# Attention maxima moved on chip without a stop in memory, and turned four slots later

## What was changed

The parts no longer pass through a tensor in memory: three transfers, one for each part, go from VectorE's tile (32 partitions of 128 values) to one row each of q's tile. The store, the wait for it and the load fall away, and the semaphore `nm_in` counts 48 in place of 16; the tile of parts is free again when `nm_in` says so. A unit's first plain score stands in slot 20 in place of 16 of the unit two before, so that 44 tiles in place of 48 lie ahead of the first exponential, and the turn of the maxima and the three parts stand in slots 21, 22 and 23 in place of 17, 18 and 19.

```diff
         def scores_at(p, s):
-            u, n = (p + 1, 16 + s) if s < 16 else (p + 2, s - 16)
+            u, n = (p + 1, 12 + s) if s < 20 else (p + 2, s - 20)
             return (u, n) if 0 <= u < NU else None

-        NFOUR = 44
+        NFOUR = 40
...
                     e.wait_ge(nm_ok, u + 1)
                     if u >= 2:
-                        e.wait_ge(nm_in[(u - 2) % 3], 16 * ((u - 2) // 3 + 1))
-                    e.dma_start(max_dram[u % 2].rearrange("c r t -> r c t"), nm_parts[0:NSC]).then_inc(nm_sent, 16)
-                    e.wait_ge(nm_sent, 16 * (u + 1))
+                        e.wait_ge(nm_in[(u - 2) % 3], 48 * ((u - 2) // 3 + 1))
                     if u >= 3:
                         e.wait_ge(st_pe, NSC * (u - 2))
-                    e.dma_start(qp[u % 3][NROW:NROW + 3, :, :],
-                                max_dram[u % 2].rearrange("c (h r) t -> c h (r t)", h=HU)).then_inc(nm_in[u % 3], 16)
+                    for c in range(3):
+                        e.dma_start(qp[u % 3][NROW + c:NROW + c + 1, :, :].rearrange("c h (r t) -> c (h r) t", r=NT),
+                                    nm_parts[0:NSC, c, :]).then_inc(nm_in[u % 3], 16)
...
             def minus(u):
                 e.wait_ge(max_pe, used.n + 1)
                 if u > 0:
-                    e.wait_ge(nm_sent, 16 * u)
+                    e.wait_ge(nm_in[(u - 1) % 3], 48 * ((u - 1) // 3 + 1))
...
-                    if s == 17 and 0 <= p + 1 < NU:
+                    if s == 21 and 0 <= p + 1 < NU:
                         minus(p + 1)
                     if s == 17 and not odd and gate:
                         spread_end(1, g_var)
-                    if s == 17 and p == -1:
+                    if s == 21 and p == -1:
                         minus_part(0, 1)
                         minus_part(0, 2)
-                    if s in (18, 19) and 0 < p + 1 < NU:
-                        minus_part(p + 1, s - 17)
+                    if s in (22, 23) and 0 < p + 1 < NU:
+                        minus_part(p + 1, s - 21)
...
                 if s == 0:
-                    e.wait_ge(nm_in[u % 3], 16 * (u // 3 + 1))
+                    e.wait_ge(nm_in[u % 3], 48 * (u // 3 + 1))
...
-                    if s == 17 and 0 <= p + 1 < NU:
+                    if s == 21 and 0 <= p + 1 < NU:
                         max_turn(p + 1)
```

## What the kernel has to compute

```python
x = x + attn_a(_layernorm(x))      # layernorm, Mamba mixer, layernorm, two-layer FFN; x is 8 x 512 x 256
x = x + ffn(_layernorm(x))         # gated recurrence over the 8 batches, then tanh of a product
x = x + attn_b(_layernorm(x))      # attention, below
x = x + ffn(_layernorm(x))

def attn_b(x, w_att_val, wv_w, wv_b, out_w, out_b):     # 16 heads of 16
    x_h = x.reshape(b, t, h, d).transpose(0, 2, 1, 3)
    xw = jnp.einsum('bhtd,hde->bhte', x_h, w_att_val)
    att = jnp.einsum('bhte,bhse->bhts', xw, x_h) / jnp.sqrt(d)
    att = jax.nn.softmax(att, axis=-1)
    vx = (x @ wv_w.T + wv_b) in heads
    o = jnp.einsum('bhts,bhsd->bhtd', att, vx)
    return o.transpose(0, 2, 1, 3).reshape(b, t, e) @ out_w.T + out_b
```

## Baseline

| | |
|---|---|
| time, median of 3 | 1515.91 us |
| the profiled execution: its time, its span | 1515.18 us, 1513.4 us |
| TensorE busy | 1366.0 us (90%) |
| VectorE busy | 1127.2 us (74%) |
| ScalarE busy | 861.5 us (57%) |
| GpSimd busy | 642.4 us (42%) |
| the maxima, L1469 | 512 of 686 ns, 343.2 us |
| plain scores, L2007 / shifted ones, L2022 | 512 of 400 ns / 512 of 385 ns |
| parts to memory, back into q's rows | 16 transfers of 24 KB each way |

### Profiler output for the unedited kernel

One profiled execution on the slowest core, in us unless ns is written; L12 is line 12 of the kernel. 1 busy time (PEld: TensorE's weight loads), 2 busy tenths in 40 slices (PEclk: granted clock), 3 DMA queues, 4 the chain that ended last, 5 costly groups with the idle time before them and its releaser, 6 DMA issues.

```text
span 1513.4 us, 17340 instructions
## 1 busy us (share of the span) xinstructions
PE 1366.0 (90%) x5574; PEld 665.2 (44%) x5574; DVE 1127.2 (74%) x1810; ACT 861.5 (57%) x1494; POOL 642.4 (42%) x386
## 2 busy tenths in 40 slices
PE   6427799999999998999878899999999999999998
PEld 2103445455555545455432344444435454444444
DVE  4889888989999898941288887777868677777235
ACT  6656776777677673531225656556465656555633
POOL 2596969796969684822133222122131312100000
PEclk9757999999999999999968999999999999999999
DMA  4843343444352534112073433333331432330145
GB/s 138 287 145 113 126 154 127 140 138 140 112 155 93 173 115 138 28 42 70 0 188 92 92 79 91 76 88 85 72 97 46 102 83 59 70 70 3 39 142 168
DMA packets 94106, 158.04 MB, mean 104 GB/s; under 512 B 8720, under 2 KB 74832, under 8 KB 91088
## 3 DMA queue, kind: packets, MB, share of 16 engines
q1 hardware_dynamic: 94016, 156.94, 35.6%
HBM read 110.91 MB, written 46.01 MB: 104 GB/s over the span
## 4 chain that ended last, share of the span: by engine, by line
PE 62%; DVE 15%; issue 10%; POOL 6%; ACT 5%; DMA 2%; SPq 0%; POOLq 0%; ACTq 0%; DVEq 0%
PE psum L1071 23%; PE psum L2099 8%; PE psum L2033 7%; PE psum L2007 6%; PE psum L2022 5%; DVE mx L1469 5%; PE psum L1975 4%; DVE psum L567 3%; PE psum L1123 2%; POOL hb L1004 2%; PE psum L1096 1%; DVE middle L550 1%; DVE stats L1445 1%; ACT back L797 1%; PE psum L2194 1%
## 5 line engine op out<-in xcount | busy, mean ns | idle before, releaser
L1725 ACT ACTIVATE pw<-psum 128x512 f32<-128x512 f32 x512 | 302.0, 598 | 272.9 <-PE psum L2022 269.9
L1469 DVE TENSOR_REDUCE mx<-psum 128x1 f32<-128x512 f32 x512 | 343.2, 686 | 144.8 <-PE psum L2007 143.7
L1004 POOL TENSOR_TENSOR hb<-ddb,bcb 128x1024 f32<-128x1024 f32 x127 | 296.8, 2360 | 68.1 <-DVE middle L550 54.0
L567 DVE TENSOR_TENSOR_SCAN psum<-psum,hb 128x512 f32<-128x512 f32 x224 | 261.6, 1213 | 22.9 <-POOL hb L1004 13.7
L2007 PE MATMUL psum<-kp,qp 96*128 96x512 bf16 x512 | 202.6, 400 | 22.6 <-DVE mx L1469 18.6
L793 ACT ACTIVATE psum<-ddb,A_neg 128x512 f32<-128x512 f32 x256 | 165.4, 682 | 83.8 <-DVE hb L570 67.1
L2022 PE MATMUL psum<-qp,kp 99*128 99x512 bf16 x512 | 196.6, 385 | 5.3 <-ACT pw L1725 4.6
L1904 POOL TENSOR_TENSOR rstd<-rstd,neg_half 128x4 f32<-128x4 f32 x15 | 15.3, 1018 | 402.1 <-DVE rstd L1454 402.1
L570 DVE TENSOR_TENSOR hb<-psum,bcb 128x1024 f32<-128x1024 f32 x112 | 137.2, 1225 | 3.9
L2033 PE MATMUL psum<-pw,v_sb 128*32 128x512 f32 x1024 | 124.9, 605 | 0.5 <-ACT pw L1725 0.5
L1071 PE MATMUL psum<-back,w 128*128 128x512 f32 x256 | 114.9, 600 | 4.0 <-ACT back L809 1.9
(11 more groups left out here) (217 smaller groups left out, 2087.2 us busy)
## 6 DMA issues: line engine op xcount, KB each, us to landing
ddb<-dd SPq DMA_DIRECT2D x64, 512.0 KB, 6.5
bcb<-bc SPq DMA_DIRECT2D x32, 512.0 KB, 6.7
parts<-parts_sb SPq DMA_DIRECT2D x96, 128.0 KB
qp<-parts SPq DMA_DIRECT2D x30, 256.0 KB, 7.6
dd<-dd_out SPq DMA_DIRECT2D x7, 1024.0 KB, 5.2
kp<-parts SPq DMA_DIRECT2D x15, 384.0 KB, 4.5
x_back<-x_dram SPq DMA_DIRECT2D x9, 512.0 KB, 8.0
qp<-parts SPq DMA_DIRECT2D x34, 128.0 KB, 6.1
```

The costliest lines, as they stand in the source:

```text
L567: e.tensor_tensor_scan(to[:, g, :], a[:, g, :], h[:, g, :], 0.0, ALU.mult, ALU.add).then_inc(scan_ok, 1)
L1004: e.tensor_tensor(hb[n % NHB], ddb[k % NSLOT][:, 1:2, :].to_broadcast([P, 2, L]), bcb[q][:, 0, :, :], ALU.mult).then_inc(bx_ok, 2 if n == ...
L1469: used.up(e.tensor_reduce(mx[u % 2][:, n:n + 1], score_bank(used.n), AXIS.X, ALU.max))
L1725: e.activation(pw[n % NPW], bank(5 + n % 2), ACT.Exp, scale=HD ** -0.5).then_inc(exp_ok, 1)
```

## On the chip

About level: a run takes 0.18% less time than it did.

The change makes the kernel 0.18% faster: 1513.76 us against 1516.98 us (medians of 18 runs each), ratio 0.9982, interval 0.9974 to 0.9989. The forecast was 1518.2 us, slower than before.

The account below looks back on a forecast made before the run. Attention was taken as bound by VectorE's maxima before the first exponential, then by TensorE, held only where VectorE's queue runs behind. Terms -2.5, +0.8 and +4 summed to +2.3 us: 1518.2 us predicted, range 1512.5 to 1523.5.

Parts of the forecast that it names:

- Dropping memory brings nothing by itself: Attention stage: the parts' trip through memory isn't on the path; some 11 us of slots remain, far above both trips.
- Four maxima fewer at the start, 2.5 us less: Ahead of the first exponential, VectorE does four maxima fewer at 0.63 us each: 2.5 us less.
- They come back in unit 14 for 0.8 us: The four tiles return in unit 14's slots without scores: at most 1.5 us of TensorE, probably half, +0.8 us.
- the +4 us for the steady units: Turn and parts, about 1.5 us, move into even units' full slots 21 to 23: net +0.7 us in each of six.
- The other outcome that was named, near 1513.5 us: Slack at slot 26 absorbs the moved 1.5 us; only the shorter start and vanished 0.46 us waits count.

## Looking back

### Why the prediction was wrong

The main cause of the outcome is the order of work, not the route: with the new order and the parts still going through memory the kernel was as fast as with the whole change (1514.05 and 1513.76 us), and with the new route alone it was as slow as before (1516.76 beside 1516.51 us). Single profiles show where the order acts. The start of attention, from its first plain score to its first shifted product, became 4.2 us shorter: 2.4 us by four tiles fewer ahead, 1.7 us by one cast that no longer met a GpSimd operation. The steady units 2 to 13, in which the turn of the maxima moved from slot 17 to 21, gave 1.7 us in sum in place of costing 4. The two units ahead of them took 1.7 us of this back, and unit 14 another 1.3. The kernel went from 1516.98 to 1513.76 us (ratio 0.9982), where +2.3 us over the time before had been forecast.

- **"Dropping memory brings nothing by itself" was right.** With the on-chip transfers alone the kernel took 1516.76 us beside 1516.51 for the one before (ratio 1.0003, 0.9994 to 1.0011). With the new order and the parts still going through memory it took 1514.05 us (0.9983). A transfer through memory needed 2.4 us from the store's to the load's issue, and VectorE had over 6 us of maxima left when the store went out.
- **"Four maxima fewer at the start, 2.5 us less" was right.** Two kernels that differ only by the four tiles took 33.51 and 31.08 us from the first score to the first shifted product: 2.43 us.
- **"They come back in unit 14 for 0.8 us" was right in kind**: the same two kernels took 34.99 and 35.93 us in that unit, 0.94 us. A further 0.40 us of that unit comes from the later turn and was in no term.
- **The start lacked a term.** VectorE casts the maxima to bf16 to split them into parts. One of these casts took 2.03 us beside a GpSimd operation, and 0.21 us without. The forecast moved these instructions and never looked at the durations of their one instance at the start. With the turn and the parts alone moved to the later slots the start went from 35.25 to 33.51 us, and VectorE's busy time in it fell by 1.95 us, 1.93 of them in the casts. The Trainium skill, "SBUF — State Buffer", section "Who interferes with whom", says that a cast of VectorE in a mode with two ports and a GpSimd operation exclude each other for the whole of an instruction. The trace agrees in that the later of the two waited: the GpSimd operation started first and ended at 803.12 us, the cast at 803.20. In which mode the cast ran isn't shown.
- **The step that failed is the +4 us for the steady units.** The kernel saved 1.7 us in them instead. Its first half held: in even units the later turn meets the long apply of VectorE (a normalisation of 2.3 us), and TensorE's waits went from 0.46 and 0.42 to 1.12 and 0.87 us. The units 6, 8 and 10 became 0.61 us longer each, where 0.7 had been said, and the six even units 2 to 12 sum to +3.0 us. But the odd units were taken as unchanged, and they are not. The turn, a TensorE transposition, takes one of two banks in rotation, so that the score behind it waits for the maximum of the score just before it. In an odd unit it used to stand in a slot without other work, and the next score started 0.83 us after its shifted product; with the turn elsewhere it started 0.22 us after it. The slot that the turn went to has 1.0 us of gate products behind it, which cover the maximum. Odd units became 0.63 us shorter each, and one of them (unit 5) 1.55, since a second wait of 0.69 us went with it; ahead of that one a gate product of VectorE had taken 2.32 us beside a GpSimd operation, and 0.68 us after the change. The odd units 3 to 13 sum to -4.7 us. The wait of 0.46 us had been read in one even unit, and was credited to the even units only, although every unit from 3 to 13 had it. With the turn moved in odd units only the kernel took 1511.80 us (0.9972): their gain stayed and the even units' loss did not come.
- **The odd units' gain isn't that of the casts.** Before the change the first cast of the parts took 0.97 or 0.98 us in units 3, 5, 7, 9 and 11, beside a GpSimd operation too, and about 0.2 us afterwards. It stands behind the wait, under value products that keep TensorE for 1.92 us. Unit 13 had no such cast and still became 0.63 us shorter.
- **The other outcome that was named, near 1513.5 us, came close in number and not by its mechanism.** It rested on the slack at slot 26 of the even units absorbing the moved work, so that only the shorter start and the vanished waits of 0.46 us count. The wait at slot 26 grew from 0.42 to 0.87 us, and the even units lost 3.0 us. The vanished waits did pay, but only in the odd units, and 1.7 us came from the cast, which this outcome didn't have either.
- **+1.7 us of the stretch up to unit 2 isn't fully explained.** From the first shifted product to slot 5 of unit 1 the kernel lost 0.57 us, and from there to slot 5 of unit 2 1.10 us. With the turn alone moved this whole stretch lost 2.65 us, with the turn moved in odd units only 1.48, and with the new route alone nothing (-0.1), so the later turn brings the loss and the four tiles fewer take about 1.0 us of it back. TensorE's waits for the maxima in it grew from 2.5 us to 4.5 after the full change, 4.5 with the turn alone and 3.3 with it in odd units only. The granted clock of TensorE (1.00 is the level of 2.4 GHz, 0.50 that of 1.2) differed as well: from 32 to 38 us after the first shifted product it was 0.84 before and 0.77 after, from 52 to 60 us it was 0.85 and 0.80, so that part of these stretches ran at the lower level. In the 12 us ahead of the first of them TensorE was busy for 10.2 us before and 9.5 after. From 892 to 1456 us the clock was 1.00 in the kernel before. How much of the 1.7 us is waits and how much is clock wasn't separated.

The sum as it was: start -2.4 and -1.7, first units +1.7, even units +3.0, odd units -4.7, unit 14 +1.3: about -2.9 us, from one profile of each kernel.

### What to carry to other kernels

When a fixed order is shifted, price the slot that is left and the slot that is entered in each kind of unit, not only in the one with the crowded slots: here both kinds had the same wait of 0.46 us to lose, and the odd units had nothing to pay for it. Look at the durations of the few instances at the start and end by themselves: a minimum, median and maximum of 214, 215 and 2026 ns, as the casts had here, holds a collision that moves with the order. A trip through memory that other work covers was worth nothing here, and a test of the route alone shows it.

### What the runs showed of the hardware

- A cast of VectorE of 32x128 values took 0.21 us alone and 2.03 and 2.02 us when it started 0.28 us into a GpSimd operation of 2.23 us; started 0.54 us before the end of one it took 0.61 us. In the steady units one took 0.97 us when it started 1.24 us into an operation of 2.13 us. In each of these the cast ended 0.07 to 0.08 us after the GpSimd operation. The long apply of the even units looks the same: two instructions of 0.40 us as a rule, one of them up to 1.99 us, before the change at 1159.57 us beside a GpSimd operation from 1159.06 to 1161.41 us. It wasn't tried by itself.
- The execution of units repeats closely: from unit 2 on, unit lengths of the six kernels agree within 0.02 us where their order is the same, so that effects of 0.6 us per unit, 0.04% of the time, can be read from a single profile. The timed median of the kernel before was 1515.91 us over its first 3 runs, 1516.98 over all 18 of them and 1516.51 over 29 others.
- Three transfers of 8 KB within on-chip memory, from 32 partitions into one each, landed 1.9 us after issue (median; 1.8 us with the route alone changed); the store of 24 KB to memory landed 1.4 us after its own, with the load still to come.
